# First self attention of a two-layer decoder: tiles staggered over five stages, one score matmul for two sequences, transposed attended sums, work moved to GpSimd

## The edit

Each engine now handles five tiles at a time, one in each of the stages A to E, and a loop step moves every tile on by one stage (`tile_steps` was in the kernel and is used by another phase with the same five stages). Queries and keys go into one padded tile in which the second sequence has the second half of a head's slot; a matmul against two stacked identities folds the keys, so that one score matmul of 32 rows and 128 columns serves both sequences. The attended sums come out transposed, features on partitions, in four strips of 32 partitions of the array, and their separate transposes go. ScalarE copies the transposed probabilities and the keys out of PSUM; GpSimd takes the maximum with 1e-10 on them in SBUF and adds the output bias to the rows. PSUM is no longer doubled by tile: four banks hold scores, two the probabilities, one the front and one the back of the chain.

```diff
+    PER = P // SLOT
...
+        fold = mem.sbuf("a0_fold", [P, S])
...
-        qpad, kpad = two("qpad", [P, H, SLOT]), two("kpad", [P, H, SLOT])
...
+        xn, xnT = two("xn", [P, D]), two("xnT", [P, KT, SEQS * P])
+        qkpad = two("qkpad", [P, 2, H, SLOT])
+        qT, kT = two("qT", [P, QUADS, P]), two("kT", [P, QUADS, S])
...
-        mx, den = two("mx", [P, H]), two("den", [P, H])
+        mx, den = mem.sbuf("a0_mx", [P, H]), mem.sbuf("a0_den", [P, H])
...
-        o = two("o", [P, D])
...
-        bank = mem.banks("a0")
+        ps_s = mem.psum("a0_ps_s", [P, PER, 512])
+        ps_p = [mem.psum(f"a0_ps_p{i}", [P, 512])[:, :] for i in range(2)]
+        ps_f, ps_b = (mem.psum(f"a0_ps_{n}", [P, 512])[:, :] for n in ("f", "b"))
...
+                pool.wait_ge(sems["loaded"], 16 * LOADS)
+                def hold(sem, value):
+                    if not isinstance(value, int) or value > 0:
+                        pool.wait_ge(sem, value)
+                        pool.sem_inc(sems["pool_held"], 1)
+                def bias_rows(u):
+                    hold(sems["xn_ready"], u.n)
+                    nc.gpsimd.tensor_tensor(x_sb[:, u.t, :], x_sb[:, u.t, :], bo[:, :], ALU.add).then_inc(sems["biased_x"], 1)
+                def clamp(u):
+                    hold(sems["p0_ready"], u.n)
+                    hold(sems["p1_ready"], u.n)
+                    nc.gpsimd.tensor_scalar(pT[u.i][:, :, :], pT[u.i][:, :, :], 1e-10, None, ALU.max).then_inc(sems["clamped"], 1)
+                def pool_step(A, B, C, D, E):
+                    if A:
+                        clamp(A)
+                        bias_rows(A)
+                tile_steps(pool, pool_step, TILES, 5)
...
+                    first(nc.vector.memset(qkpad[i][:, :, :, :], 0.0))
+                    first(nc.vector.memset(vblk[i][:, :, :, :, :], 0.0))
...
+                first(nc.vector.tensor_tensor(fold[:, :], ident[:, 0:S], ident[:, S:P], ALU.add))
...
-                with dve.Fori(0, TILES // 2) as pair:
...
+                nc.vector.memset(mx[:, :], 0.0).then_inc(sems["cleared"], 1)
+                def normal(u):
+                    wait_positive(dve, sems["xT_ps"], u.n - 2)
+                    nc.vector.tensor_scalar(xn[u.i][:, :], x_sb[:, u.t, :], mv[:, u.t, 0:1], mv[:, u.t, 1:2], ALU.subtract, ALU.mult).then_inc(sems["xn_ready"], 1)
+                def pads(u):
+                    dve.wait_ge(sems["qk_ps"], u.n)
+                    wait_positive(dve, sems["k_ps"], u.n - 2)
+                    for b in range(SEQS):
+                        rows = slice(b * S, (b + 1) * S)
+                        last = nc.vector.tensor_tensor(qkpad[u.i][rows, :, :, b * DH:(b + 1) * DH], ps_f[rows, :].rearrange("p (j h d) -> p j h d", j=2, h=H),
+                                                       bqkv[rows, 0:2, :].rearrange("p j (h d) -> p j h d", h=H), ALU.add)
+                    last.then_inc(sems["pads_ready"], 1)
+                def values_out(u):
+                    dve.wait_ge(sems["v_ps"], u.n)
+                    wait_positive(dve, sems["attended_ps"], u.n - 2)
+                    for j in range(2):
+                        rows = slice(j * S, (j + 1) * S)
+                        vv = ps_b[rows, :].rearrange("p (b h j d) -> p b h j d", b=SEQS, h=PAIRS, j=2)
+                        bv = bqkv[rows, 2, :].rearrange("p (h j d) -> p h j d", h=PAIRS, j=2)
+                        for b in range(SEQS):
+                            last = nc.vector.tensor_tensor(vblk[u.i][rows, b, :, j, :], vv[:, b, :, j, :], bv[:, :, j, :], ALU.add)
+                    last.then_inc(sems["v_ready"], 1)
+                def bias_scores(u):
+                    dve.wait_ge(sems["scores_ps"], u.n)
+                    wait_positive(dve, sems["p1_ps"], u.n - 2)
+                    for r in range(PER):
+                        hs = slice(r, H, PER)
+                        last = nc.vector.scalar_tensor_tensor(s[u.i][:, hs, :], ps_s[:, r, 0:QUADS * S].rearrange("p (c k) -> p c k", c=QUADS), float(DH) ** -0.5,
+                                                              bias[:, hs, :], ALU.mult, ALU.add)
+                    last.then_inc(sems["biased"], 1)
+                def shift(u):
+                    dve.wait_ge(sems["biased"], u.n)
+                    nc.vector.tensor_reduce(mx[:, :], s[u.i][:, :, :], AX.X, ALU.max).then_inc(sems["max_ready"], 1)
+                    dve.wait_ge(sems["max_ready"], u.n)
+                    nc.vector.tensor_tensor(s[u.i][:, :, :], s[u.i][:, :, :], bcast_last(mx[:, :], S), ALU.subtract).then_inc(sems["shifted"], 1)
+                def divide(u):
+                    dve.wait_ge(sems["exp_ready"], u.n)
+                    nc.vector.tensor_reduce(den[:, :], s[u.i][:, :, :], AX.X, ALU.add).then_inc(sems["den_ready"], 1)
+                    dve.wait_ge(sems["den_ready"], u.n * 2 - 1)
+                    nc.vector.reciprocal(den[:, :], den[:, :]).then_inc(sems["den_ready"], 1)
+                    dve.wait_ge(sems["den_ready"], u.n * 2)
+                    nc.vector.tensor_tensor(s[u.i][:, :, :], s[u.i][:, :, :], bcast_last(den[:, :], S), ALU.mult).then_inc(sems["probs_ready"], 1)
+                def add_out(u):
+                    dve.wait_ge(sems["y_ps"], u.n)
+                    dve.wait_ge(sems["biased_x"], u.n)
+                    nc.vector.tensor_tensor(x_sb[:, u.t, :], x_sb[:, u.t, :], ps_b[:, 0:D], ALU.add).then_inc(sems["added"], 1)
+                def vector_step(A, B, C, D, E):
+                    if D:
+                        divide(D)
+                    if C:
+                        bias_scores(C)
+                    if D:
+                        values_out(D)
+                    if B:
+                        pads(B)
+                    if C:
+                        shift(C)
+                    if A:
+                        normal(A)
+                    if E:
+                        add_out(E)
+                tile_steps(dve, vector_step, TILES, 5)
...
-                with act.Fori(0, TILES // 2) as pair:
...
+                def tokens_out(u):
+                    act.wait_ge(sems["xT_ps"], u.n)
+                    wait_positive(act, sems["qk_ps"], u.n - 2)
+                    wait_positive(act, sems["v_ps"], u.n - 2)
+                    doubled(nc.scalar.copy, xnT[u.i], ps_f[:, 0:D]).then_inc(sems["xnT_ready"], 1)
+                def queries_out(u):
+                    act.wait_ge(sems["q_ps"], u.n)
+                    wait_positive(act, sems["scores_ps"], u.n - 2)
+                    nc.scalar.copy(qT[u.i][:, :, :], ps_f.rearrange("p (c n) -> p c n", c=QUADS)).then_inc(sems["qT_ready"], 1)
+                def keys_out(u):
+                    act.wait_ge(sems["k_ps"], u.n)
+                    wait_positive(act, sems["scores_ps"], u.n - 2)
+                    nc.scalar.copy(kT[u.i][:, :, :], ps_f[:, 0:QUADS * S].rearrange("p (c n) -> p c n", c=QUADS)).then_inc(sems["kT_ready"], 1)
+                def exponents(u):
+                    act.wait_ge(sems["shifted"], u.n)
+                    nc.scalar.activation(s[u.i][:, :, :], s[u.i][:, :, :], ACT.Exp).then_inc(sems["exp_ready"], 1)
+                def probs_out(u, part):
+                    act.wait_ge(sems[f"p{part}_ps"], u.n)
+                    wait_positive(act, sems["attended_ps"], u.n - 2)
+                    nc.scalar.copy(pT[u.i][:, 4 * part:4 * part + 4, :], ps_p[part].rearrange("p (c n) -> p c n", c=4)).then_inc(sems[f"p{part}_ready"], 1)
+                def attended_out(u):
+                    act.wait_ge(sems["attended_ps"], u.n)
+                    wait_positive(act, sems["y_ps"], u.n - 2)
+                    nc.scalar.copy(oT[u.i][:, :, :], ps_b[:, 0:D].rearrange("p (k n) -> p k n", k=KT)).then_inc(sems["oT_ready"], 1)
+                def scalar_step(A, B, C, D, E):
+                    if D:
+                        probs_out(D, 1)
+                    if C:
+                        exponents(C)
+                    if B:
+                        keys_out(B)
+                    if A:
+                        tokens_out(A)
+                    if D:
+                        attended_out(D)
+                    if C:
+                        probs_out(C, 0)
+                    if A:
+                        queries_out(A)
+                tile_steps(act, scalar_step, TILES, 5)
...
-                with pe.Fori(0, TILES // 2) as pair:
...
+                pe.wait_ge(sems["cleared"], 1)
+                def hold(sem, value):
+                    if not isinstance(value, int) or value > 0:
+                        pe.wait_ge(sem, value)
+                        pe.sem_inc(sems["held"], 1)
+                def turn_rows(u):
+                    pe.wait_ge(sems["xn_ready"], u.n)
+                    wait_positive(pe, sems["kT_ready"], u.n - 1)
+                    transpose_tile(nc, ps_f, xn[u.i], ident).then_inc(sems["xT_ps"], 1)
+                def project_pairs(u):
```

(143 more changed lines are left out.)

## The computation

```python
def _L0_attn_ref(qkv, in_proj, in_proj_bias, out_w, out_b, alibi_slopes):
    D_MODEL = 256
    NUM_HEADS = 16
    D_HEAD = D_MODEL // NUM_HEADS
    SCALE = 1.0 / np.sqrt(D_HEAD)
    ...
    proj = qkv @ in_proj.T + in_proj_bias
    q, k, v = jnp.split(proj, 3, axis=-1)
    ...
    scores = jnp.einsum('bhqd,bhkd->bhqk', q, k) * SCALE
    ...
    scores = scores + rel[None, None] * alibi_slopes[None, :, None, None]
    ...
    scores = jnp.where(causal_mask[None, None], -jnp.inf, scores)
    attn = jnp.maximum(jax.nn.softmax(scores, axis=-1), 1e-10)
    attended = jnp.einsum('bhqk,bhkd->bhqd', attn, v)
    ...
    return attended @ out_w.T + out_b
...
x = x + _L0_attn_ref(_layernorm(x, axis=-1), L0_attn_in_proj, ...)
```

## The kernel as it stood

| | before |
|---|---|
| time, median of 3 runs | 8161.44 us (8159.08 to 8182.43) |
| profiled execution, its own time | 8200.94 us |
| its span | 8199.2 us |
| TensorE matmul busy | 6635.7 us (81%) |
| VectorE busy | 5436.6 us (66%) |
| ScalarE busy | 4031.7 us (49%) |
| GpSimd busy | 2661.4 us (32%) |
| mean granted TensorE clock | 0.838 of full speed |

### Profiler output for the unedited kernel

The page is one execution under the profiler, slowest core; times in us unless marked ns, Lnnn a source line. Parts: engine busy times, 40 slices in busy tenths (PEclk is TensorE's granted clock), DMA queues, the critical chain, the costliest instruction groups (busy, mean ns, idle before and its releaser), DMA issues. The chain is left out here.

```text
span 8199.2 us, 201722 instructions
## 1 busy us (share of the span) xinstructions
PE 6635.7 (81%) x71072; PEld 4742.2 (58%) x71073; DVE 5436.6 (66%) x11534; ACT 4031.7 (49%) x7817; POOL 2661.4 (32%) x4595
## 2 busy tenths in 40 slices
PE   5666999987727888888888888888888888799484
PEld 4556899964414555555555555555555555588442
DVE  5556666654237777777777777777778877544464
ACT  1112333321216666666666666666666666355121
POOL 0000000012124455454554554554555555200402
PEclk7777888888958888888988898988889988688597
DMA  0000000011210000000000000000000000000212
GB/s 28 0 0 15 5 4 4 4 43 55 88 42 12 14 11 13 13 11 13 13 11 13 11 13 13 13 11 13 11 13 13 13 11 14 8 10 8 95 61 92
DMA packets 136074, 172.62 MB, mean 21 GB/s; under 512 B 29104, under 2 KB 110096, under 8 KB 135184
## 3 DMA queue, kind: packets, MB, share of 16 engines
q1 hardware_dynamic: 122896, 135.34, 5.4%
q0 software_dynamic: 13056, 35.67, 1.4%
HBM read 128.74 MB, written 42.21 MB: 21 GB/s over the span
## 5 line engine op out<-in xcount | busy, mean ns | idle before, releaser
L1365 POOL MEMSET m_earlier<- 128x64 f32 x2 | 0.3, 152 | 2233.1 <-POOLq L2850 2233.1
L2693 PEld LDWEIGHTS d_ps_tx<-d_W,d_NT 64*64 64x64 f32 x10240 | 384.8, 145 | 398.8 <-issue 398.7
L2615 PE MATMUL d_ps_kv<-d_xnT,d_wqkv 128*128 (+1 forms) x1024 | 594.6, 710 | 4.2 <-DVE d_y L2235 3.2
L2235 DVE SCALAR_TENSOR_TENSOR d_y<-d_ps_kv,d_head,d_y 128x504 f32<-128x504 f32 (+2 forms) x768 | 556.3, 724 | 62.8 <-ACT d_y L2456 44.0
L2275 DVE TENSOR_TENSOR d_kq<-d_qkv,d_pre 128x512 f32<-128x512 f32 x768 | 530.4, 691 | 96.1 <-issue 92.9
L2321 DVE TENSOR_TENSOR d_W<-d_W,d_ps_tx 128x256 f32<-128x256 f32 x512 | 214.2, 418 | 458.3 <-PE d_ps_tx L2705 458.3
L2693 PE MATMUL d_ps_tx<-d_W,d_NT 64*64 64x64 f32 x10240 | 473.0, 236 | 49.6 <-DVE d_W L2321 39.9
L2680 PEld LDWEIGHTS d_ps_level<-d_kq,d_ks 128*64 128x64 f32 x10240 | 420.9, 166 | 150.3 <-DVE d_kq L2275 101.4
L2680 PE MATMUL d_ps_level<-d_kq,d_ks 128*64 128x64 f32 x10240 | 496.9, 257 | 3.3 <-DVE d_kq L2275 3.3
L2153 POOL TENSOR_TENSOR d_lnu<-d_lnu,d_z 128x512 f32<-128x512 f32 x128 | 163.1, 1275 | 1019.9 <-ACT d_lnu L2497 1019.9
L2119 POOL TENSOR_TENSOR d_roots<-d_radicand,d_power 128x20 f32<-128x20 f32 x128 | 459.8, 3592 | 10.0
(11 more groups left out here) (462 smaller groups left out, 17846.9 us busy)
## 6 DMA issues: line engine op xcount, KB each, us to landing
d_wqkv<-in_d_wqkv SPq DMA_DIRECT2D x128, 384.0 KB, 3.1
m_xg<-m_rows_in SPq DMA_DIRECT2D x144, 128.0 KB, 2.0
m_rows_out<-m_ye SPq DMA_DIRECT2D x144, 128.0 KB, 1.7
b_ctx<-in_ctx SPq DMA_DIRECT2D x64, 128.0 KB, 2.0
d_wg<-in_d_wg SPq DMA_DIRECT2D x128, 64.0 KB, 2.7
x_sb<-in_x SPq DMA_DIRECT2D x8, 512.0 KB, 7.5
m_wgu<-in_m_wgu SPq DMA_DIRECT2D x2, 2048.0 KB
out<-x_sb SPq DMA_DIRECT2D x8, 512.0 KB, 5.7
```

The source lines that it names most:

```text
L2235: ins = nc.vector.scalar_tensor_tensor(out3, in3, head[A.i][:, tap:tap + 1], out3, ALU.mult, ALU.add)
L2615: last = nc.tensor.matmul(ps_qkv[j], wqkv[u.i][:, j, kt, :], xnT[:, kt, tokens(u)], start=(kt == 0), stop=(kt == KT - 1))
L2693: last = nc.tensor.matmul(ps_t[rows, j * S:(j + 1) * S], NT[rows, l - 1, j, :], W[i][rows, 0, j, :], start=True, stop=True)
```

## Measured

The edit saved 3.5% of the run time.

| | before | after |
|---|---|---|
| time, median | 8170.16 us (5 runs, 8159.08 to 8182.43) | 7881.7 us (5 runs, 7872.36 to 7885.76) |
| ratio after/before, 95% interval | | 0.9651 [0.9633, 0.9669] |
| span of the profiled execution | 8199.2 us | 7871.7 us |
| TensorE / VectorE / GpSimd busy | 6635.7 / 5436.6 / 2661.4 us | 6441.0 / 5383.5 / 2781.6 us |

The kernel is 288 us faster; the interval is 270 to 300 us. The forecast was 7928 us, from 7870 to 7995. The spans of the two profiled executions differ by more, 327.5 us; the part behind the first attention, whose code is the same, took from 7455 to 7507 us in the six profiled executions of this document, so that the surplus is no gain of the change.

The account below looks back on a forecast made before the run. Pair-chain latency bounded the first attention (655 us); staggered, the busier engine, TensorE, plus ties would set 12.3 us steps. About 33.5 steps make 412 us, plus 10 us gives 422 us: 233 us saved, 7928 us, from 7870 to 7995.

Parts of the forecast that it names:

- a pair's chain: First attention before: no engine saturated, chain latency sets the time; a pair starts every 40.96 us, sixteen make 655 us.
- A step under the stagger: Staggered first attention: the busier engine sets the step, expected at some 12.3 us, above the 10.2 us floor.
- what ties the engines together: Staggered step: one front bank and in-order queues tie TensorE to VectorE, so 12.3 us rather than 10.2 us.
- 33.5 steps: Staggered first attention: 32 tiles and the fill make about 33.5 full steps, 412 us.
- TensorE's work: Staggered first attention: 14.3 us a tile falls to about 12.2 us, or 10.2 us at a granted clock of 0.89.
- VectorE was sized too small: Staggered first attention: VectorE's 10.9 us a tile loses clamp and key copy, leaving some 8.9 us.
- Attending in four strips: First attention on TensorE: attending, 2.9 us a tile before, estimated at half of that in four strips.
- the way that was named: Staggered step: projection, pads, transposes, scores and next bias tie TensorE to VectorE through one front bank and in-order queues.
- The rival: Staggered step: waits run in sequence, 8.9 plus 12.2 makes 21.1 us, kernel about 8215 us; chance of slower 0.02.
- the 10 us outside the loop: First attention: code outside the staggered loop adds 10 us to the steps' 412 us, making 422 us.

## Afterwards

### Why the prediction was right, and which of its steps missed

**The main cause.** The largest part of the gain is the overlap of the tiles. Taken apart by kernels that were timed, the phase loses 98 us by TensorE's trims alone (folded keys, one score matmul for both sequences, sums that come out transposed) in the old order of pairs, 137 us more when the tiles are staggered, and 42 us more when clamp, key copy and output bias leave VectorE: 276 us together, beside 288 us in the kernel's time. The order matters: with everything of the change but the stagger the kernel took 8163.77 us, a ratio of 0.9987 [0.9971, 1.0004] to before, since in pairs the moved work costs 102 us, and eats the trims. On top of all the rest the stagger is worth 281 us of the phase (696.9 - 415.9). What is a detour in a chain of latencies cost nothing here once other tiles filled the wait. The parts are those of one order of taking the change apart; neither the trims within the stagger on their own nor the stagger without the trims was timed.

**What the chain costs, before.** The forecast began with a phase of 655 us set by a pair's chain, 40.96 us, in which neither TensorE (70 us in 100) nor VectorE (53) is saturated. That held: when clamp, key copy and output bias left VectorE in the pairs with TensorE's trims, it was busy 47 us in 100 in place of 68, and the phase still grew by 102 us, 4.0 us a pair of it behind the softmax, where GpSimd clamps. Time followed the chain, not the busy engine.

**A step under the stagger: the term that was mis-sized.** The forecast put a step at 12.3 us: 10.2 us of TensorE as the busier engine, and 2.1 us for what ties the engines together. It is 10.5 us: VectorE is the busier engine, with 9.6 us (91.28 us in 100), and the ties add 0.9. That is 1.8 us too much in 33.5 steps (32 tiles and the fill of the stages), 60 us. Some 16 us came back, 15 of them by one pause that the forecast did not have: where the loop takes over from the written-out first steps, a step took 25.3 us, and TensorE stood 9.1 us without a wait that the profile shows. So 7928 us were forecast and 7881.7 us measured, within the range of 7870 to 7995 us, near its lower end. That it lies inside is in part luck: without the pause, by an estimate from these figures, the kernel would have taken some 7867 us, below the range. Three sizes were off:

- TensorE's work was put at 12.2 us a tile at a granted clock of 0.74, and the step at a clock of 0.89. In the steady stretch the clock is 1.00, the higher of TensorE's two levels (2.4 GHz) all the time, after 0.74 in the pairs, where TensorE stood 9.6 us for each softmax. TensorE is busy 86.35 us in 100, 9.1 us a step; the clock by itself would account for that, as 12.2 x 0.74 is 9.0.
- VectorE was sized too small: 8.9 us forecast, 9.6 us measured. The forecast took its 10.9 us a tile before (and TensorE's 14.3) from a stretch of 100 us, which is no whole number of pairs; over one whole pair (366.12 to 407.08 us) VectorE is busy 22.44 us, 11.2 a tile, and TensorE 27.79, 13.9 a tile. And the two wider pads (1.39 us, where the two adds before took 0.84) outweigh the output bias that left (0.43).
- Attending in four strips was put at half of 2.9 us a tile. It takes 0.65 us, but part of that is the clock, 0.50 before and 1.00 after. At 0.50 a tile took 2.92 us before and 1.08 us in the pairs with TensorE's trims, a factor of 2.7 (two tiles in the first line, from before; one in the second, from those pairs). The Trainium skill, TensorEngine Tiling (Array Packing), Performance Considerations, says that with 32 streamed columns one swaps the stationary and the streamed operand and gets four column tiles; the trace agrees that this pays, with 2.7 at one clock.

```profile
394.96 5.84 PE L346 MATMUL a_ps<-a_vblk,a_pT 128*64 128x32 f32 x64
```

```profile
381.14 1.08 PE L294 MATMUL a_ps<-a_pT,a_vblk 128*32 128x64 f32 x32
```

**What sets the step.** The forecast said that one front bank and in-order queues tie the engines together (projection, pads, transposes, scores, next bias), so that neither engine's busy time alone is the step. That there is such a tie was right; the way that was named is not the longest one. In the trace a step runs on VectorE from the bias of the scores through values, pads, row maximum, subtraction and normalisation to the add to x, 7.0 us in one queue; the add frees the one back bank, for which TensorE waits 0.49 us, and values, row transposes and the next scores there take 3.3 us. The way from the pads straight through TensorE's queue is 0.49 us shorter. A run bears this out: without the row maximum and its subtraction VectorE lost 2.45 us of its work in each step and fell from 91 to 71 us busy in 100, but the step fell from 10.5 to 10.05 us, and the kernel took 7880.63 us, the same as with them. TensorE's wait for the add was gone, and a third way was the longest, over the transposes of the probabilities, ScalarE's exponents, for which VectorE waited 1.48 us, and the division.

The Trainium skill, Perfetto Trace Analysis, Identifying the Most-Contended Engine, calls the engine of highest occupancy the most contended and says to optimise it first. VectorE's 91% is the highest of the stretch, and most of the loop lies on it; yet 2.45 us less of it gave 0.45 us. Work added to it does count: with 2.1 us put back (clamp 1.28, key copy 0.42, bias 0.42 us) the phase ended 42 us later, and a step took 11.47 us where TensorE ran at the higher clock, 12.83 us where part of its work ran near the lower one. At 10.5 us several ways are nearly balanced, so that VectorE's queue binds as soon as it grows, and another way as soon as it shrinks.

**The other side.** The rival was that the waits in a step add up to 21.1 us and the kernel is slower, near 8215 us (8223 with the 10 us outside the loop, which its sum left out). TensorE's waits for VectorE in a step of 10.5 us were 0.72 us (the pads) and 0.49 us (the freed back bank), so it did not come about.

### What to carry to other kernels

Before moving work to a slower engine, see whether its time lies in an open chain or in a wait that another tile fills: the same move cost 102 us in lockstep pairs and gave 42 us under a stagger. Under a stagger, follow one step of the timeline until it closes on itself, and look for the next longest way as well: a cut is worth only the distance to it, 0.45 us here for 2.45 us of work, whatever the busiest engine's share. Compare durations of TensorE at one granted clock: here the overlap took the clock from 0.74 to 1.00, and of attending's 4.5 times shorter duration a factor of 2.7 was the change of form. Read a share of busy time over a whole number of periods.

### What the runs showed of the hardware that was not expected

GpSimd's maximum over 128x1024 takes 2.77 us, with VectorE idle (2767 ns in the pairs) or busy (2776 ns under the stagger), where VectorE does the same clamp out of PSUM in 2 x 0.68 us. The Trainium skill, GPSIMD Engine Reference, Engine selection, calls work of one input roughly line-rate on GpSimd; the measurement says twice as long as on VectorE and decides here. GpSimd's addition of the output bias (128x256) took 0.73 us on average in the pairs and 1.35 us under the stagger. In the kernel after, the addition meets VectorE's division, which reads two tiles in SBUF, and the one that starts second is the longer one. In the steady steps the addition starts 0.38 us behind the division and takes 1.42 us:

```profile
257.79 1.22 DVE L251 TENSOR_TENSOR a_s<-a_s,a_den 128x1024 f32<-128x1024 f32 x1
...
258.17 1.42 POOL L175 TENSOR_TENSOR x_sb<-x_sb,a_bo 128x256 f32 x1
```

At 72.73 us it starts 0.04 us ahead of the division: it takes 0.71 us, and the division 1.76 us in place of 1.22. In the pairs, where it takes 0.73 us, VectorE mostly waits meanwhile. Why the two lengthen each other was not tried.
